# Spread stage: edge attributes copied into the row buffer by GpSimd, one tile behind each scatter

**Profile.** The page is one execution under the profiler, slowest core; times in us unless marked ns, Lnnn a source line. Parts: engine busy times, 40 slices in busy tenths (PEclk is TensorE's granted clock), DMA queues, the critical chain, the costliest instruction groups (busy, mean ns, idle before and its releaser), DMA issues. The chain is left out here.

```text
span 6445.6 us, 163418 instructions
## 1 busy us (share of the span) xinstructions
PE 4862.6 (75%) x33039; PEld 3091.7 (48%) x33040; DVE 5125.5 (80%) x26009; ACT 4123.9 (64%) x10790; POOL 2968.1 (46%) x4497
## 2 busy tenths in 40 slices
PE   1367777777777774888888888886089999984977
PEld 0244444444444442444444444443055555554977
DVE  6578888888888873999999999998878888884022
ACT  3056666666666663888888888886188898880000
POOL 1357777777777775666666666664000000000000
PEclk8589998999999997999999999998599999996978
DMA  8856666666666665555555555554077787773866
GB/s 238 258 197 229 221 214 224 221 222 221 222 215 224 221 224 180 154 156 156 155 156 157 155 154 155 156 155 106 0 202 213 213 222 214 213 208 153 337 264 236
DMA packets 905821, 1259.83 MB, mean 195 GB/s; under 512 B 267668, under 2 KB 774531, under 8 KB 884180
## 3 DMA queue, kind: packets, MB, share of 16 engines
q1 hardware_dynamic: 783812, 843.53, 47.2%
q0 software_dynamic: 88656, 333.99, 13.5%
q10 hardware_dynamic: 33216, 80.75, 3.4%
HBM read 832.07 MB, written 425.87 MB: 195 GB/s over the span
## 5 line engine op out<-in xcount | busy, mean ns | idle before, releaser
L872 POOL DMA_INDIRECT rows<-rowS,idx x1616 | 1626.7, 1007 | 521.1 <-issue 492.1
L1559 DVE CUSTOM_DVE_ANT_1 junk<-bufh,attb 128x128 bf16<-128x128 f32 x7296 | 1736.3, 298 | 7.3 <-ACT bufh L1599 4.7
L1528 POOL TENSOR_SCALAR one<-io128b,bufh 128x128 bf16<-128x128 bf16 x912 | 814.4, 893 | 724.7 <-DMA bufh<-rows 724.7
L2249 PE MATMUL psm<-msg,onem 128*128 128x260 f32 x3648 | 1009.4, 402 | 137.4 <-issue 58.0
L1128 PE MATMUL psa<-one_c,one_s 128*128 128x392 bf16 x2352 | 562.0, 350 | 475.7 <-ACT cnts L1014 420.0
L2249 PEld LDWEIGHTS psm<-msg,onem 128*128 128x128 f32 x3648 | 619.5, 189 | 527.1 <-issue 472.9
L955 DVE TENSOR_SCALAR one_c<-ioc,code 128x392 bf16<-128x392 f16 x2352 | 794.8, 338 | 13.8
L2216 DVE TENSOR_TENSOR msg<-oj,alpha 128x512 f32<-128x512 f32 x912 | 631.2, 692 | 185.4 <-issue 91.7
L1639 PE MATMUL pre<-P3h,oneT 128*128 x5472 | 756.5, 274 | 0.0
L1595 ACT ACTIVATE lg<-pre 128x512 f32<-128x512 f32 x912 | 544.9, 598 | 305.7 <-PE pre L1639 299.7
L147 ACT ACTIVATE dist_m<-io,nloA 128x128 f32<-128x128 f32 x1824 | 632.2, 394 | 140.8 <-PE psm L2249 88.6
(11 more groups left out here) (284 smaller groups left out, 8066.6 us busy)
## 6 DMA issues: line engine op xcount, KB each, us to landing
bufh<-rows SPq DMA_DIRECT2D x912, 322.0 KB, 3.0
oj<-rows SPq DMA_DIRECT2D x912, 256.0 KB
adj<-adj SPq DMA_DIRECT2D x98, 1568.0 KB, 8.4
adj<-cnts ACTq DMA_DIRECT2D x49, 1568.0 KB
eaS<-in_edge_attr_dram SPq DMA_DIRECT2D x201, 256.0 KB
low<-dlow SPq DMA_DIRECT2D x202, 252.0 KB
rows<-blanktail POOLq DMA_DIRECT2D x20, 1610.0 KB
rows<-fill POOLq DMA_DIRECT2D x100, 322.0 KB
```

The costliest lines, as they stand in the source:

```text
L872: eng.indirect_dma_start(out=m["rows"][h], out_offset=bass.IndirectOffsetOnAxis(ap=idx[s][:, k:k + 1], axis=0), in_=rows[s][:, k, :], in_o ...
L1528: eng.tensor_scalar(one[j % PRE][:, 1, :], m["io128b"][:, :], buf[j][:, 1, 0, C + D:C + D + 1], 0.0, ALU.add, ALU.is_equal).then_inc(secon ...
L1559: ins = eng.tensor_tensor_reduce(junk[q][:, k * H + h, :, :], buf[j][:, k, :, h * D:(h + 1) * D], attb[:, :, h, :], 1.0, 0.0, ALU.mult, AL ...
L2249: mm = eng.matmul(psm[j][:, 0:C + H], one[q][:, k, :], msg[q][:, k, :], start=(k == 0), stop=(k == UT - 1))
```

**Starting point.**

| what | value |
|---|---|
| median of 3 runs | 6450.21 us (6449.01 to 6454.32) |
| profiled execution, its own time | 6447.45 us |
| profiled execution, span | 6445.6 us |
| VectorE busy | 5125.5 us (80%) |
| TensorE matmul busy | 4862.6 us (75%) |
| ScalarE busy | 4123.9 us (64%) |
| GpSimd busy | 2968.1 us (46%) |
| GpSimd, indirect DMAs of line 872 (1616) | 1626.7 us busy, 521.1 us idle just before them |
| HBM traffic | 195 GB/s over the span |

**Reference program.**

```python
edge_index = jnp.stack([src, dst])          # 206250 edges, 6250 nodes, 64 features
# layer 0, attention over edges; i, j = edge_index
out_i = softplus(concat([x[i], edge_attr]) @ W).reshape(-1, 4, 64)
out_j = softplus(concat([x[j], edge_attr]) @ W).reshape(-1, 4, 64)
alpha = softplus((concat([out_i, out_j], -1) * att).sum(-1))
alpha = softplus(batch_norm(alpha))
alpha = segment_softmax(alpha, i)
aggr  = segment_sum(out_j * alpha[:, :, None], i)
x = layernorm(x + aggr.mean(1) + bias)
# layer 1, two graph convolutions, relu, residual, layernorm
```

**Modification.** A wait in the middle of a group's scatters (for TensorE's first product of the next group) is gone. The copy of the edge attributes into the row buffer moves from ScalarE (one instruction of 128x512) to GpSimd (eight of 128x64, one behind each scatter, for the group that comes next). GpSimd waits, ahead of a group's first scatter, until the next group's row buffer is free and its attributes are loaded; ScalarE has a wait for the free buffer ahead of its exp instead.

```diff
--- before.py
+++ after.py
@@ -861,8 +861,21 @@
 
         @block.gpsimd
         def _(eng):
+            def ea_there(b, s):
+                wait(eng, sent[s], b * 16 * K)
+                eng.wait_ge(ea_in[s % 2], ea_landed(b, s))
+                eng.sem_inc(begun, 1)
+
+            def keep_ea(s, k):
+                ins = eng.tensor_copy(rows[s][:, k, C:C + D], eaS[s % 2][:, k, :])
+                if k == K - 1:
+                    ins.then_inc(ea_kept, 1)
+
             def scatter(b, s, h=1):
                 t = step(b, s)
+                nxt = later(b, s, 1)
+                if exists(*nxt):
+                    ea_there(*nxt)
                 eng.wait_ge(ea_kept, t + 1)
                 eng.wait_ge(idx_ready, t + 1)
                 for part in range(2):
@@ -872,13 +885,16 @@
                         eng.indirect_dma_start(
                             out=m["rows"][h], out_offset=bass.IndirectOffsetOnAxis(ap=idx[s][:, k:k + 1], axis=0),
                             in_=rows[s][:, k, :], in_offset=None).then_inc(sent[s], 16)
-                    if part == 0 and exists(*later(b, s, 1)):
-                        eng.wait_ge(pre_ready[0], t + 2)
+                        if exists(*nxt):
+                            keep_ea(nxt[1], k)
 
             def blocks(b, h):
                 for s in range(NR_BUF):
                     scatter(b, s, h)
 
+            ea_there(0, 0)
+            for k in range(K):
+                keep_ea(0, k)
             by_half(eng, blocks)
             after(eng, scatter)
             for s in range(NR_BUF):
@@ -1018,6 +1034,8 @@
                 t = step(b, s)
                 eng.wait_ge(pre_ready[h], t + 1)
                 wait(eng, out_ready[h], t)
+                if h == 0:
+                    wait(eng, sent[s], b * 16 * K)
                 eng.activation(lg[h][:, :, :], pre[h][:, :, :], ACT.Exp,
                                accum_out=m["exps"][:, span(2 * t + h, 1)]).then_inc(exp_done[h], 1)
                 eng.wait_ge(exp_done[h], t + 1)
@@ -1030,9 +1048,6 @@
                 eng.wait_ge(turned_ready, t + 1)
                 wait(eng, pre_ready[1], t - 1)
                 eng.activation(eaT[s % 2][:, :, :], turned[:, :, :], ACT.Copy).then_inc(evacuated, 1)
-                wait(eng, sent[s], b * 16 * K)
-                eng.wait_ge(ea_in[s % 2], ea_landed(b, s))
-                eng.activation(rows[s][:, :, C:C + D], eaS[s % 2][:, :, :], ACT.Copy).then_inc(ea_kept, 1)
 
             def body(b, s, u=None):
                 nxt = later(b, s, 1)
```

**Estimate beforehand.** The prediction took GpSimd's scatter issue to pace the stage. To the 6450 us before it added 470 us for copies and 20 us for landed rows, with 0 for the removed wait: 6940 us, between 6680 and 7200.

**Effect.** The kernel now needs 9.3% more time.

The changed kernel takes 7051.92 us (median of 8 runs, 7028.09 to 7073.19) against 6450.62 us before (8 runs): a ratio of 1.0931, 95% interval 1.0912 to 1.095. It is 601 us slower, inside the predicted range of 6680 to 7200 us.

What follows compares the result with a forecast made beforehand.

Steps and rivals of the forecast that it cites:

- GpSimd paces the stage: In the scatter stage, GpSimd's scatters and gaps fill the time: 10.5 us a group, about 2,130 us over 202 groups.
- The mid-group wait is worth about 0: GpSimd's removed wait within a group's scatters ended nothing visible, so its removal brings about 0.
- ScalarE's relief brings nothing: ScalarE loses a 0.63 us copy and a wait of about 1.1 us in each group, but does not pace.
- The copies cost 470 us: Eight GpSimd copies at 0.29 us, gaps unchanged, lengthen a group by 2.3 us to 12.8 us; 470 us over 202 groups.
- GpSimd would stand on landed rows: Ahead of group t GpSimd must wait until group t-3 has landed; overlapping with the copies, 20 us added.
- a lag of 28 us: Landing of group t-3's rows some 28 us behind their last issue; if kept, 12.9 us a group; slower issue should shorten it.
- The strongest way to the other side: Copies run inside the 0.30 us gaps, the lag shrinks, ScalarE's relief helps: 6370 us; chance of faster 0.06.
- the slow scatters: A few slow GpSimd scatters that ScalarE's relief might take out: 10.1 us a group instead of 10.5.

**Why the prediction was right, and which of its steps missed.**

The measured outcome: 7052 us against 6451, 601 us slower. The main cause is that the copies of the edge attributes, once on GpSimd, are done late, the last of them behind a group's last scatter, and that SyncE's in-order queue waits for them, with the pair loads of the next group behind: 277 us, what four attribute buffers instead of two gave back. Issuing the pair and window loads ahead of the load that waits, with two buffers, gave back 254 us. The same four buffers in the kernel before changed nothing (6449.9 us). The second is the copies themselves, 202 us, and the third GpSimd's wait for its own last copy, 112 us. The runs form a chain. From the kernel before, 6449 us, to it with eight useless copies a group, 6651: 202 us. From there to the changed kernel with four attribute buffers and each copy one place earlier, 6663: 12 us, which no run takes apart. With the copies in their places, 6775: 112 us. With two buffers, 7052: 277 us. The sum is 603 us, which is the difference from the 6449 us that the kernel before took beside these runs. The shares are those of this order of steps; no run tried another.

Point by point:

- GpSimd paces the stage, and what is added to it lengthens the stage: right for the kernel before. Eight copies a group that nobody reads, on an otherwise unchanged kernel, cost 202 us. In the changed kernel it no longer paces alone: it stood 391.5 us for ScalarE's logarithm, at the end of the chain behind SyncE's late loads.
- The mid-group wait is worth about 0: right. Without it the kernel before took 6448.7 us, ratio 0.9999.
- ScalarE's relief brings nothing, as it does not pace: no run shows a gain, and none takes that relief alone. ScalarE's busy time fell from 4123.9 to 4016.6 us, and the kernel got slower.
- The copies cost 470 us, as 0.29 us each plus an unchanged gap: the term was more than twice too large. The copy was well estimated (0.26 us), the condition "if the gap ahead of each scatter stays" was false: 0.30 us fell to 0.16 us, so that a scatter with its copy takes 1.39 us instead of 1.26, and measured by themselves the copies cost 202 us.
- GpSimd would stand on landed rows, with a lag of 28 us between a group's last issue and its landing, and that would cost 20 us: this step failed as a reading of the trace. I took the scatter at 1211.56, which the profile put down to VectorE's indices, for the first of its group. Counted in eights from the stage's first scatter, the group began at 1206.30, and the ScalarE copy at 1218.38 was for the group four behind it. That copy waited for the rows of the group begun at 1206.30 themselves, whose issue had ended at 1216.61 (rows below), 1.8 us earlier, and over the stage the 126 copies that a landing released came 2.5 us on average behind the end of the issue (median 1.8 us). The Trainium skill, Perfetto Trace Analysis, section DMA Instruction — SWDGE (GPSIMD), says that the interval the profiler shows for such an instruction ends with the generation of descriptors and not with the landing of data; the trace agrees, the wait for the landing ending those 2.5 us later. After the change a single wait of 0.3 us for landed rows shows ahead of GpSimd's scatters.
- With the groups miscounted I also missed the slack that was there. VectorE had a group's indices ready 23.5 us ahead of its first scatter. The change cut that to 4.6 us, because it tied SyncE's loads, and behind them the other engines, to GpSimd's copies: the prediction followed the new waits of GpSimd and ScalarE, but did not ask who else waits for the semaphore that the moved copy sets. That was the largest term, 277 us, and it had none in the sum. A copy term 268 us too large stood in for it and for the 112 us of GpSimd's wait on itself. The total came out near by that exchange, not by its terms: that was luck.
- The strongest way to the other side, copies hidden in the gaps, was half true: half of the gap does hide. It could not have made the kernel faster, since a copy and the rest of the gap, 0.24 + 0.16 us, are longer than the gap of 0.30 us. Nor did ScalarE's relief take out the slow scatters: from start to start within a group the mean lay 0.045 us above the median before and 0.040 us after.

Of the group that was miscounted, in the kernel before, the first scatter and the last:

```profile
1206.30 0.96 POOL L872 DMA_INDIRECT rows<-rowS,idx  x1 [0.30 <-issue]
...
1215.65 0.96 POOL L872 DMA_INDIRECT rows<-rowS,idx  x1 [0.30 <-issue]
```

Left open: the 12 us of the chain, and why the wait at a group's head was longest in every fourth group (5.4 us). The store of the adjacency block, 1568 KB, goes out just then (one was issued at 1217.08), and in these groups VectorE began with the first pair load 5.8 us after its issue on average, against 2.4 to 4.4 us in the others. That the store is the reason is not shown: no run left it out.

**What to carry to other kernels.**

When an instruction moves to another engine, list every engine that waits for its semaphore, not only the one that consumed its result: a copy that was done between two and three groups ahead on an engine with slack became the last thing done on the pacing one, and an in-order queue of loads stood behind it. Before an engine's wait is read from a timeline, count the instructions of a loop from its start, since an inferred releaser does not mark where a group begins. And a producer's last instruction should not stand right ahead of the wait for it: the same copies one place earlier gave back 112 us here.

**What the runs showed of the hardware.**

- A gap of 0.30 us between two indirect DMAs of GpSimd shrinks to 0.16 us when a 0.24 us copy of 128x64 stands between them, while the copy has no gap ahead of it. An instruction that goes in there costs 0.12 to 0.13 us in the undisturbed pitch, about half of its duration. Over the whole stage it was 202 us for 1616 copies.
- GpSimd's wait on a semaphore that its own preceding copy sets leaves 0.84 us of idle time ahead of the next scatter; a scatter that does not wait for the copy just ahead of it has 0.16 us, and the same first scatter with the copy moved one place earlier has 0.30 us, the gap behind a scatter. The Trainium skill, GPSIMD Engine Reference, section 2.1 Instruction dispatch, says that completion holds back what waits for the instruction's semaphore and not the next GpSimd instruction. The trace agrees with that: 0.84 us against 0.16 us.
- VectorE's 128x128 bf16 comparisons that write operands for the adjacency matrix (`one_s`) took 0.253 to 0.255 us on average in the three kernels without GpSimd copies in this stage, and 0.276 to 0.280 us in the five with them. In the changed kernel those that overlapped a copy took 0.297 us and the others 0.268 us. That is 54 us more of VectorE's time, which did not pace the stage.
- The granted TensorE clock, a mean between its two levels of 1.2 and 2.4 GHz (1 is 2.4 GHz), was 0.91 in the stage before, with TensorE's products busy 75% of it, and 0.81 after, with 62%. What that costs the runs do not show: from 1000 to 1400 us the 64x256 products took 0.455 us at 0.91 before and 0.493 us at 0.80 after, but 0.498 us at 0.87 with four buffers and 0.439 us at 0.89 with the loads in another order.
